# Field attention: the order of scores, values and normalisation within a batch

### What does this kernel compute?

```python
# cut from the computation of the field attention, per batch of 128 tokens
q, k, v = x @ WqT1 + bq, x @ WkT1 + bk, x @ WvT1 + bv
scores  = q_h @ k_h.T * 8 ** -0.5                 # 16 heads, 128 x 128 each
p       = exp(scores - scores.max(-1))            # sums zs kept, 1/zs applied later
coh     = coherence(tanh(x @ Wc1xT + c1) @ Wc2T + bc2)
y       = (p @ v_h) * (coh / zs)
a       = (y + field) @ WoutT + bout              # attention output
h       = a * (mean(a * a) + 1e-6) ** -0.5        # normalised, goes to the gated delta rule
logits  = h @ Wba                                 # beta and alpha
```

### What was edited?

All four score tiles of the next batch are issued together, after the third of the four turns (transposes) of a batch and after the last exponential of the current batch. The values of a batch are multiplied earlier in the next one (for the third batch of a group at the end of the fourth, before the scores). The new values v are copied by VectorE at the end of the third batch instead of in the fourth. The reciprocal of the sums (norm_before) is taken before the first peaks instead of at the start of the next batch, and norm(u) before the last two peaks. On ScalarE the copy of the factors moves from the second batch to the first and the copy of the keys one tile forward.

```diff
-        def scores(n, half, b, pair, group):
-            if b == 0 and pair == 0:
+        def scores(n, half, b, group):
+            if b == 0:
                 pe.wait_ge(s["q_kept"], group + 1)
-            if b < 2 and pair == 0:
+            if b < 2:
                 pe.wait_ge(s["km_made"], group * 2 + 1 + b)
-            pe.wait_ge(s["exps"], n * HQ + 2 * pair + 2 + EXPS0 - HQ)
-            for i in (2 * pair, 2 * pair + 1):
+            pe.wait_ge(s["exps"], n * HQ + EXPS0)
+            for i in range(HQ):
...
                     turn(n, b % 2, 0)
-                    if not final or b < GB - 1:
-                        scores(*after, 0, u if b < GB - 1 else u + 1)
                     if b == 0:
                         pe.wait_ge(s["v_kept"], u + 1)
                         pe.wait_ge(s["h_kept"], u + H0)
+                        turn_factors(u, 1 - half)
+                        values_before(n, 1, 1 - half, GB - 1)
+                    if b == 1:
+                        pe.wait_ge(s["t_kept"], u + 1)
+                        coherence(range(GB // 2))
+                        pe.wait_ge(s["y_kept"], u + 1)
+                        pe.wait_ge(s["vm_made"], (u + 1) * GB)
+                        values_before(n, 0, half, 0)
+                    if b == 2:
+                        values_before(n, 1, half, 1)
+                    if b == 3:
+                        if not final:
+                            pe.wait_ge(s["v_kept"], u + 2)
+                        alpha_beta(u, range(GB // 2))
+                    turn(n, b % 2, 1)
...
                     if b == 3:
                         alpha_beta(u, range(GB // 2, GB))
-                    if not final or b < GB - 1:
-                        scores(*after, 1, u if b < GB - 1 else u + 1)
+                    turn(n, b % 2, 2)
+                    if b == 1 and not final:
+                        project_q(u + 1, 1 - half, it * 16 + 16 + 16 * half, u + 1)
+                    if b == 3:
+                        values_before(n, 0, half, 2)
+                    if b < GB - 1:
+                        scores(n + 1, half, b + 1, u)
+                    elif not final:
+                        scores(n + 1, 1 - half, 0, u + 1)
                     turn(n, b % 2, 3)
...
@@ VectorE
-                    norm_before(n, then)
                     if b == 2:
                         coherence(u, half)
                     keep_turned(n, now, 0)
-                    if b == 3 and not final:
-                        dve.wait_ge(s["vm_made"], (u + 1) * GB)
-                        keep_v(u + 1)
+                    keep_turned(n, now, 1)
+                    if b == 0:
+                        keep_y(u)
+                        sum_x(u, half, it * 16 + 16)
+                    if b == 1:
+                        keep_z(u)
+                    if b == 3:
+                        keep_alpha(u)
+                    keep_turned(n, now, 2)
+                    norm_before(n + 1, now)
                     if not final or b < GB - 1:
                         for i in range(2):
                             peaks(n + 1, then, i)
...
+                    keep_turned(n, now, 3)
+                    if b == 2 and not final:
+                        dve.wait_ge(s["vm_made"], (u + 1) * GB)
+                        keep_v(u + 1)
+                    if b == 3 and not final:
+                        norm(u)
                     if not final or b < GB - 1:
                         for i in range(2, HQ):
                             peaks(n + 1, then, i)
-                    keep_turned(n, now, 3)
```

More of the change, by code:

```diff
@@ L1706, in tensor @@
         project_v(0)
-        scores(0, 0, 0, 0, 0)
-        scores(0, 0, 0, 1, 0)
+        scores(0, 0, 0, 0)
         pe.wait_ge(s["primed"], 1)
@@ L1715, in turn_groups @@
                     n = u * GB + b
-                    after = (n + 1, half, b + 1) if b < GB - 1 else (n + 1, 1 - half, 0)
                     turn(n, b % 2, 0)
-                    if not final or b < GB - 1:
-                        scores(*after, 0, u if b < GB - 1 else u + 1)
                     if b == 0:
@@ L1722, in turn_groups @@
                         pe.wait_ge(s["h_kept"], u + H0)
+                        turn_factors(u, 1 - half)
[14 more added lines that the diff above has]
+                    if b == 0:
+                        pe.wait_ge(s["f_kept"], u + 1)
                         project_t(half)
                     if b == 1:
[L1725 to L1729, removed]
+                        coherence(range(GB // 2, GB))
+                        sum_values(u)
                     if b == 2:
@@ L1734, in turn_groups @@
                         output(u)
[L1735 to L1743, removed]
-                    if b == 3 and not final:
[L1745 to L1748, removed]
                     if b == 3:
                         alpha_beta(u, range(GB // 2, GB))
-                    if not final or b < GB - 1:
-                        scores(*after, 1, u if b < GB - 1 else u + 1)
+                    turn(n, b % 2, 2)
[7 more added lines that the diff above has]
+                        scores(n + 1, 1 - half, 0, u + 1)
                     turn(n, b % 2, 3)
-                    if b == 0:
-                        pe.wait_ge(s["t_kept"], u + 1)
-                        turn_factors(u, 1 - half)
                     if b == 1 and not final:
@@ L1761, in turn_groups @@
                         project_v(1 - half)
[L1762 to L1765, removed]
+                    if b == 3 and not final:
+                        spread_group(u)
         def spread_group(u):
@@ L1845, in turn_groups @@
                         exp_scores(n, b % 2, i)
+                        if b == 0 and i == 1:
+                            keep_f(u)
                         if b == 0 and i == 3:
                             keep_t(u)
-                        if b == 1 and i == 1:
-                            keep_f(u)
                         if b == 1 and i == 3:
@@ L1855, in turn_groups @@
                             alpha_exp(0)
-                        if b == 2 and i == 1 and not final:
+                        if b == 2 and i == 0 and not final:
                             keep_k(u + 1)
@@ L1969, in vector @@
         keep_v(0)
+        norm_before(0, 1)
         for i in range(HQ):
@@ L2012, in turn_groups @@
                         scale_alpha(u)
-                        norm(u)
         with dve.Fori(0, TURNS - 1) as it:
@@ L2020, in vector @@
         turn_groups(TURNS - 1)
-        norm_before(B, 1)
         alpha_sum(0)
```

### What does the profiler show before the change?

How to read it: one execution, slowest core, us unless ns; L and a number is a source line. 1 busy time by engine, 2 the same in 40 slices (tenths; PEclk the granted TensorE clock), 3 DMA queues, 4 the chain that set the end, 5 groups by cost and what they waited for, 6 DMA issues and landing times. The chain is left out here.

```text
span 1851.5 us, 46500 instructions
## 1 busy us (share of the span) xinstructions
PE 1545.7 (83%) x17207; PEld 1125.7 (61%) x17207; DVE 1227.5 (66%) x3268; ACT 1013.2 (55%) x3151; POOL 940.6 (51%) x1134
## 2 busy tenths in 40 slices
PE   3798619994329993899999978899999999899888
PEld 0354319994229992456666867677777777666533
DVE  7587634554434546678776866777777777488667
ACT  2354304441114440789886667776667667666553
POOL 0237754664646661325342576484675848473223
PEclk8798859996559995799998999999999999999989
DMA  2850114323112226000001342213223231321001
GB/s 71 360 181 25 33 46 119 111 76 109 56 48 69 73 60 211 29 24 25 26 18 64 90 90 65 76 48 90 62 61 76 58 77 48 96 57 47 18 12 45
DMA packets 161905, 136.70 MB, mean 74 GB/s; under 512 B 93989, under 2 KB 134118, under 8 KB 159526
## 3 DMA queue, kind: packets, MB, share of 16 engines
q1 hardware_dynamic: 151174, 114.63, 21.0%
q0 software_dynamic: 9088, 18.70, 3.1%
q10 hardware_dynamic: 1440, 0.66, 0.1%
HBM read 77.37 MB, written 56.54 MB: 72 GB/s over the span
## 5 line engine op out<-in xcount | busy, mean ns | idle before, releaser
L847 POOL DMA_INDIRECT y<-moe_y,moe_aim x156 | 177.1, 1135 | 144.8 <-DVE moe_y L987 63.0
L2978 DVE TENSOR_TENSOR delta_sv<-delta_sv,delta_zp 32x256 f32<-32x256 f32 x384 | 160.2, 417 | 95.6 <-PE delta_zp L2477 86.6
L1809 ACT ACTIVATE field_p<-field_sp,field_nm 128x128 f32<-128x128 f32 x512 | 179.8, 406 | 7.0 <-DVE field_nm L1900 6.5
L2872 POOL TENSOR_TENSOR delta_prod<-delta_ll,delta_dd 128x30 f32<-128x30 f32 (+14 forms) x210 | 128.0, 609 | 15.4
L1809 ACT ACTIVATION_READ_ACCUMULATOR field_p<-field_sp,field_nm 128x1 f32 x512 | 126.2, 247 | 0.0
L2874 POOL TENSOR_TENSOR delta_dd<-delta_dd,delta_prod 128x30 f32<-128x30 f32 (+14 forms) x210 | 117.0, 557 | 16.5
L1910 DVE COPY field_pT<-field_ptp 128x512 f32<-128x512 f32 x128 | 84.1, 672 | 34.6 <-PE field_ptp L1659 34.6
L2961 DVE SCALAR_TENSOR_TENSOR delta_la<-delta_xp,delta_ck,delta_dc 128x256 f32<-128x256 f32 x256 | 103.1, 476 | 1.7 <-PE delta_xp L2433 1.6
L1659 PEld LDWEIGHTS field_ptp<-w_ident,field_p 128*128 128x128 f32 x512 | 60.7, 148 | 57.5 <-issue 42.4
L2836 POOL TENSOR_TENSOR delta_rt<-delta_arg,delta_to_inverse 128x8 f32<-128x8 f32 x28 | 45.9, 1640 | 95.7 <-DVE delta_arg L3110 94.8
L1900 DVE TENSOR_REDUCE field_nm<-field_sp 128x4 f32<-128x512 f32 x128 | 82.1, 684 | 15.0 <-PE field_sp L1652 14.9
(11 more groups left out here) (589 smaller groups left out, 4521.5 us busy)
## 6 DMA issues: line engine op xcount, KB each, us to landing
delta_al<-alpha SPq DMA_DIRECT2D x33, 512.0 KB, 4.2
pairs<-c_none SPq DMA_DIRECT2D x16, 1032.0 KB, 17.0
moe_xg<-pairs SPq DMA_DIRECT2D x78, 129.0 KB
moe_yt<-y SPq DMA_DIRECT2D x16, 512.0 KB, 4.5
w_E<-in_E_dram SPq DMA_DIRECT2D x1, 4624.0 KB, 36.0
w_E<-in_E_dram SPq DMA_DIRECT2D x8, 578.0 KB
lanes<-delta_la SPq DMA_DIRECT2D x256, 16.0 KB, 1.6
delta_ll<-lanes SPq DMA_DIRECT2D x7, 512.0 KB, 3.3
```

The costliest lines, as they stand in the source:

```text
L847: nc.gpsimd.indirect_dma_start(results, bass.IndirectOffsetOnAxis(ap=aim[:, t % AR, j:j + 1], axis=0), y[:, t % YS, j, :], None).then_inc( ...
L1809: last = nc.scalar.activation(p[:, slot, h, :], s_ps[i][:, k, :], ACT.Exp, bias=nm[:, slot, h:h + 1], accum_out=zs[:, slot, h:h + 1])
L2872: ch.link(nc.gpsimd.tensor_tensor(pr, ll[:, a, a + 1:].unsqueeze(2).to_broadcast([128, below, a]), dd[:, a, 0:a].unsqueeze(1).to_broadcast ...
L2978: nc.vector.tensor_tensor(sv[rows, two, :], sv[rows, two, :], z_ps[2 * pair // HH][rows, at, :], ALU.subtract).then_inc(s["z_kept"], 1)
```

### How long did it take before?

| what | us |
|---|---|
| time, median of 3 runs (1855.9 to 1857.28) | 1857.01 |
| the profiled execution's own time | 1853.37 |
| its span | 1851.5 |
| TensorE busy, share of the span | 1545.7 (83%) |
| VectorE busy | 1227.5 (66%) |
| ScalarE busy | 1013.2 (55%) |
| GpSimd busy | 940.6 (51%) |
| mean granted TensorE clock, of full speed | 0.902 |

### What happened to the run time?

Slower: a run takes 1.1% more time than it did.

The changed kernel takes 1875.39 us (median of 10 runs, 1866.11 to 1877.91), the kernel before 1853.75 us in the runs that go with it (10, 1845.47 to 1857.33). The ratio is 1.0114, interval 1.0092 to 1.0136: about 21 us slower. The profiled execution has a span of 1872.7 us against 1851.5.

A forecast was written before the change was run, and what follows sets the result against it. TensorE and ScalarE both nearly full, 30.3 us a group; 31.3 to 31.9 over 8 groups costs 8 to 13 us, low clock returns perhaps 4, net 8 slower: 1865 us, 8 times in 10 between 1846 and 1879.

The forecast's parts named there:

- ScalarE's pause: Field attention, layer 1: ScalarE has nothing to exponentiate until scores (1.16 us) and first peak (0.73) are through, about 2.0 a batch.
- The sum for it: ScalarE per group of four batches: exponentials 22 us, four gaps 8, two copies 0.6 and 0.7: 31.3, to 31.9 if late.
- lateness: TensorE reaches the scores late after the side work of two batches: 0.6 us more a group.
- TensorE's relief: Field attention: four score tiles together take about 1.13 us, as a pair did, freeing TensorE about 1.06 a batch, 4.2 a group.
- the give-back at low clock: First 60 us and last groups, clock 0.78 to 0.89: TensorE sets the pace, shorter scores give back perhaps 4 us.
- The early values and normalisation only move work: Field attention: taking values and normalisation earlier only moves work; no size was given.
- The way to the other side: TensorE the real bound, gap partly covered by ScalarE's existing waits: group 29.2 us, time near 1848; faster by over 0.2%: 0.32.

### Why was the prediction right, and where its size was off?

The prediction was slower, 1865 us, in a range of 1846 to 1879; the kernel before was then 1857.01. Measured were 1875.39 us against 1853.75, 1.0114 times (1.0092 to 1.0136). Direction and range held, and the forecast loss of 8 us was too small against 21.

**The main cause, ScalarE's pause: right.** The prediction said that with all four single-buffered score tiles refilled behind the last exponential of a batch, ScalarE stands still for scores and first peak, about 2.0 us a batch less what side work fills it. The trace has 1.88 us from the start of the scores to the first exponential, and ScalarE's wait on the peaks grew from 6.5 to 50.6 us, while its waits for tanh and queries fell from 31.0 to 5.6. That this pause sets the pace is shown by making it longer. In a variant whose TensorE is given idle transposes, so that its clock stays at full (1855.36 us), VectorE did the first reduce of each batch twice. At full clock a group of four batches then took 35.19 us in place of 32.43, which is the 2.72 us of four more reduces, and the kernel took 28 us more (24 by the ratios). Without the pause, in the kernel before, a group takes 30.6 us at full clock; with it 32.4, both in the variant with idle transposes and in the one group of the changed kernel that ran at full clock throughout. That is 1.9 us a group, about 15 over eight groups, of the 15.6 us that the stage grew, and the main cause of the measured outcome.

**The sum for it: too small.** The prediction had 31.3 to 31.9 us a group where 32.4 was measured, and it held them against 30.3 for the kernel before, where the trace has 30.6: 30.3 was the width of a window. The two errors partly cancel, and the forecast of 8 to 13 us stands against about 15. At full clock the four pauses with the side work in them are about 9.1 us (waits of 0.91, 1.09, 1.36 and 2.21 on the peaks and 0.61 on the queries, the rest side work), where 8.0 and 0.6 of lateness were forecast. The longest of them is the one into which the queries fall, 2.7 us.

**TensorE's relief: right in size, worthless.** Four score tiles take 1.14 us, two took 1.13. But the 1.06 us a batch is time that TensorE rests, since ScalarE sets the pace.

**The step that failed: the give-back at low clock.** The prediction took 4 us off, since shorter scores would help where the clock is low, and took for granted that the clock would be low where it had been low. It isn't so: the long half-clock stretches of the kernel before (777 to 784 and 965 to 975 us) went, and a stretch of 3.4 us came ahead of six of the eight groups, just where values and scores stand ahead of ScalarE's pause, so that the pause there is 3.78 us in place of 2.21. With 24 idle transposes a group put into TensorE's rests, the clock stayed at 1.00 from 748 us on and the kernel took 1855.36 us, 1.0039 times the one before (1.0018 to 1.0061). Between first and last exponential it was 257.1 us, against 270.7 for the change: the half clock costs the change 13.6 us. The kernel before paid for half clock too: it took 255.1 us there, where eight groups of 30.6 would be about 242, an estimate (the 257.1 us are 2.3 less than eight groups of 32.4, and the same is taken off here). So the net of the clock is near zero (13.6 against about 13), not a gain of 4, and the difference of 15.6 us in this stage is about that of the pauses. The other 5 or 6 us of the 21 lie before and behind the stage in the profiled executions, where nothing was changed; their cause stays open.

**"The early values and normalisation only move work": wrong as a statement on its own.** Put into the old order with paired scores they made ScalarE wait up to 8.8 us for the factors and the kernel took 1911.1 us, 62 more than the one before. The joined scores put alone into the kernel before took 1903.49 us, 54 more, and with the moves added the loss is 21. Each part is bad without the other, so the loss can't be split between them, and how much of either is order and how much clock was not separated: idle transposes in the kernel with joined scores alone left it at 1896.96 us with the clock still falling.

**The way to the other side** (TensorE the real bound, 29.2 us a group, 1848 us) did not come: at full clock throughout, the period was still 32.4.

### What carries over to other kernels?

Before several tiles are issued together to spare one engine, ask how many buffers they have: with one buffer each, whoever reads them stands still for the whole refill, and two engines that were both full are then both idle in turn. Side work is laid out for the pauses there are, so undo or move the parts of such a change together and not one by one. And when a change frees TensorE, look at the granted clock of each window, not only at the mean of the run: here 3.4 us of half clock at the wrong place took 1.6 us of the 34 that a group lasts.

### What did the hardware show that was not expected?

The changed kernel with 24 more transposes a group, which nobody reads, is 14 to 20 us faster (by ratios or by medians): 13.6 us of that are in the field attention, where the clock stays at full. In the change, the granted clock fell to 1.2 GHz ahead of six groups, each time behind a stretch in which TensorE's rests were at most 1.8 us long; in the one looked at, it was busy 4.51, 4.07, 4.09 and 4.10 of each 5 us ahead of the fall. The filled kernel, busy 3.8 to 4.9 of each 5, stayed at 2.4 GHz. But the fall comes behind a full TensorE too: in the kernel before, TensorE alone (window, us, busy, clock, DMA share, GB/s):

```profile
765.00:770.00 5.00, 4.81 (x50) 1.00 0.00 0
770.00:775.00 5.00, 5.00 (x35) 1.00 0.15 56
775.00:777.30 2.30, 2.30 (x23) 1.00 0.00 0
777.30:785.00 7.70, 7.70 (x50) 0.56 0.00 0
```

The fall (6.8 us at half clock, from 777.3) came behind 12 us with hardly a rest in the record. (The Trainium skill, "TensorE: Matmul & The Clock Gate", section "HAM oscillation — how this bites in real kernels", tells of a kernel whose waits between bursts make the clock fall again and again, each burst starting slow. The change is such a case by its effect, and with the waits filled the fall was gone; but here it comes in the midst of work and not in a long wait, and the clock of the kernel before falls without one.) What exactly decides it, no run here shows.
